# Moving a feed-forward prologue into the last slots of a state-space scan

## The chip, the cores and the metric

One core of a Trainium2 chip runs the whole layer in one launch. The metric is the device time of one execution in microseconds (us). The engines are TensorE (PE, with its weight loads as PEld), VectorE (DVE), ScalarE (ACT), GpSimd (POOL) and SyncE (SP), which here only issues DMAs. They run apart from each other and meet at semaphores.

## The reference, cut to what matters

```python
h = W_eff[x]                                   # 2048 tokens, 512 wide, 64 trained rows added to the table
h = h + mixer(_layernorm(h))                   # state-space scan, 48 heads, 4 sequences of 512
h = h + ffn(_layernorm(h))
# mixer: ys from the scan and the convolution; then
y = _rms(y, inner_norm_w) * silu(z)            # over 3072 channels
out = x + y @ out_proj_w.T
# ffn, three times the same linear layer:
def _linear_bit(x, w, g):
    xq = _act_quant(_rmsnorm(x, g))            # per token: scale to 127 by the largest value, round
    wq = _ternary_quant(w)                     # s = mean|w|; round(tanh(w / s)) * arctanh(s)
    return xq @ wq.T
ffn = _linear_bit(silu(_linear_bit(x, w1, g1)) * _linear_bit(x, w2, g2), w3, g3)
```

The mean square of `y` runs over all 3072 channels. So the kernel sums the output projection over all heads without the root, and multiplies each token's row by the root `r` at the end. With the normalised input (`resid`) added this is `h1`, the input of the feed-forward part's layer norm.

## The kernel before

The kernel has three parts, each a block of five engine programs with a barrier behind it. `front` gathers the rows, writes `resid` to memory and makes the step sizes. `mixer` takes the 48 heads in 12 groups of 4. Each group runs 16 slots, one for each tile of 128 tokens: 4 sequences (`i`) of 4 chunks (`q`). `ffn` takes the 16 tiles one after another.

A **slot** `s` of the scan does, on each engine in this order:

- PE: the projection of slot `s + 4` (`p_proj`, none from slot 12 of the last group on), the output projection of slot `s - 2` (`p_o`, L768), the scan's product `p_y` (L816, L818) and the state's `p_s` (L832).
- ACT: the decay matrix of slot `s + 1` from the row `cum_row` (L881 to L889), `x_dec` (L897), then `g_hi` and `sq` of slot `s - 1` (L903, L906).
- DVE: `gate` of slot `s - 1` (L1032), the mask on `m_t` (L1067), `acc` += `p_o` (L999), `y` (L1085), `c_dec` of slot `s + 1` from `e_row` (L1094), `h_next` (L1101).
- POOL: sums of squares in `y_acc` (L1138), `g_lo` (L1143), `h_dec` (L1159).
- SP: the next rows into the single buffers `cum_row` (L677) and `e_row` (L694), each once its readers are done.

Slots 16 and 17 stand only behind the last group and finish `gate`, `p_o` and `acc`. Beside the scan each group turns one twelfth of the feed-forward weights into ternary numbers: four pieces of 512 columns, through `stage` (tanh on ACT, L868), `piece` (rounded on DVE, L987) and a store to `tern_scratch` (L667).

**The prologue of `ffn`** follows the barrier. SP loads 16 tiles of `resid`, four ahead, with the 8 ternary pieces of `w1` and `w2` between them (L1280, L1287), then `w3`. PE sums `y_acc` over partitions (L1348). DVE makes the 16 tokens' roots `r` by a chain of small steps (`newton_rsqrt`, L70 to L75), then `h1` of each tile (L1464) and its statistics (L1468), then mean and variance (L1473 to L1481) with a second chain, then prepares tiles 0 and 1 (L1499 to L1519): product with the gain, largest value, scale. ACT quantises them (L1376), PE turns them over (L1314), ACT copies them out (L1389).

**A body** `t` of `ffn` runs four column blocks: PE multiplies `w1` and `w2` (`p_w`, L1333), ACT applies silu (`sw`, L1411), DVE multiplies (`ff_h`, L1569), POOL multiplies by `g3` (`u`, L1440). Between them DVE walks a chain of small steps for tile `t - 1`, prepares tile `t + 2`, and writes the result of tile `t - 3`. At its end ACT quantises tile `t + 2` and the hidden row of tile `t - 1` (L1376, L1383). The first thing in the next body on DVE is the largest value of the hidden row (L1532), which needs all of POOL's four products. The order of the work is written out by hand on each engine; a semaphore count stands for each step.

## Time and profile before

| | us |
|---|---|
| median of 3 runs (lowest, highest) | 1591.76 (1585.24, 1592.78) |
| the profiled execution's own time | 1590.37 |
| its span, first to last instruction | 1588.6 |
| DVE busy in the span | 1292.9 |
| PE busy | 1446.8 |
| ACT busy | 1183.9 |
| POOL busy | 543.6 |

Most of the span is the scan. The page cuts the span in 40 slices of 39.7 us; slices 33 and 34 hold the change from `mixer` to `ffn`. There the strip of PE falls from 9 to 3 and then 4 tenths, DMA rises from 4 to 9 and 5, and the clock granted to TensorE is 7 tenths in both, against 9 in nearly all others. The share of an engine over the whole span says little here: the change touches some 26 us before the barrier, 43 us behind it, and the first six bodies.

### The profile page before, as it was taken

The numbers are of one execution on the slowest core, as the hardware profiler recorded it, in microseconds if no ns is written. First come the engines' busy times: TensorE is split into PE (matmuls) and PEld (weight loads), VectorE is DVE, ScalarE is ACT, GpSimd is POOL, SyncE is SP. The second block draws the span as 40 slices with busy tenths as digits, with TensorE's granted clock in tenths as the row PEclk, the third lists the DMA queues.
The fourth block names the chain that finished last, engine by engine and source line by source line (L and its number), as shares of the span: only waits on it lengthen the run. The fifth ranks groups of instructions, "written<-read, shape, count | busy, mean of one in ns | idle before, by whom it ended". The sixth has DMA issues, their size and how long they took to land. (4 is left out here: it accounts for less than half of the span.)

```text
span 1588.6 us, 29547 instructions
## 1 busy us (share of the span) xinstructions
PE 1446.8 (91%) x8726; PEld 1047.2 (66%) x8726; DVE 1292.9 (81%) x2776; ACT 1183.9 (75%) x2900; POOL 543.6 (34%) x641
## 2 busy tenths in 40 slices
PE   6765899999999999999999999999999993489998
PEld 2554667777777777777777777777777772144443
DVE  7433688898988988888988888989889886788885
ACT  2444988788888888788787787887887871388886
POOL 6320223333333333333333333333333331254442
PEclk6887999999999999999999999999999997799999
DMA  4136653334344443434433344343433435300000
GB/s 139 40 95 236 200 164 122 123 119 122 119 128 126 126 116 125 123 118 131 116 124 124 119 123 125 116 127 113 134 117 125 121 103 187 138 14 21 20 20 34
DMA packets 101557, 182.44 MB, mean 115 GB/s; under 512 B 16304, under 2 KB 25776, under 8 KB 99696
## 3 DMA queue, kind: packets, MB, share of 16 engines
q1 hardware_dynamic: 100128, 176.47, 35.4%
q0 software_dynamic: 1280, 4.20, 0.9%
q8 instruction: 68, 1.11, 0.3%
q14 instruction: 81, 0.66, 0.1%
HBM read 164.76 MB, written 15.86 MB: 114 GB/s over the span
## 5 line engine op out<-in xcount | busy, mean ns | idle before, releaser
L768 PE MATMUL p_proj<-x_hi,wi_hi 128*128 128x512 f32 x768 | 239.8, 434 | 25.8 <-DVE wi_lo L959 13.1
L881 ACT ACTIVATE m_t<-cum_row,cum_col 128x128 f32<-128x128 f32 x768 | 244.3, 391 | 15.5 <-DMA cum_row<-cum_scratch 8.1
L1143 POOL TENSOR_TENSOR g_lo<-gate,g_hi 128x256 fp32r<-128x256 f32 x192 | 147.6, 769 | 223.7 <-issue 109.7
L1050 DVE SCALAR_TENSOR_TENSOR conv<-p_proj,half,conv 128x511 f32<-128x511 f32 (+2 forms) x288 | 214.9, 746 | 7.9 <-ACT conv L916 1.1
L768 PE MATMUL p_proj<-x_lo,wi_hi 128*128 128x512 f32 x768 | 211.5, 397 | 0.0
L768 PE MATMUL p_proj<-x_hi,wi_lo 128*128 128x512 f32 x768 | 211.0, 396 | 0.0
L768 PEld LDWEIGHTS p_proj<-x_hi,wi_hi 128*128 128x128 f32 x768 | 139.5, 191 | 66.0 <-DVE conv L1054 19.2
L1094 DVE TENSOR_TENSOR c_dec<-e_row,c_t 128x512 f32<-128x512 f32 x192 | 132.4, 689 | 60.6 <-DMA e_row<-ecum_scratch 59.9
L1159 POOL TENSOR_TENSOR h_dec<-h_next,e_row 128x256 f32<-128x256 f32 x96 | 84.1, 876 | 275.1 <-DVE h_next L1101 275.1
L1138 POOL TENSOR_TENSOR y_acc<-y_acc,sq 128x256 f32<-128x256 f32 x178 | 130.9, 735 | 115.2 <-ACT sq L906 108.0
L768 PEld LDWEIGHTS p_proj<-x_lo,wi_hi 128*128 128x128 f32 x768 | 145.3, 189 | 35.2
L768 PEld LDWEIGHTS p_proj<-x_hi,wi_lo 128*128 128x128 f32 x768 | 144.7, 188 | 35.2
L1067 DVE TENSOR_TENSOR m_t<-m_t,cb 128x512 f32<-128x512 f32 x192 | 137.9, 718 | 26.4 <-ACT e_last L889 25.6
L897 ACT ACTIVATE x_dec<-x_tok,e_last 128x64 f32<-128x64 f32 x576 | 151.4, 333 | 0.0
L818 PE MATMUL p_y<-m_t,x_tok 128*64 128x128 f32 x1536 | 149.9, 273 | 0.0
L1440 POOL TENSOR_TENSOR u<-ff_h,g 128x512 f32<-128x512 f32 x64 | 95.7, 1505 | 148.1 <-DVE ff_h L1569 147.6
L1333 PE MATMUL p_w<-tern,q_t 128*128 128x512 bf16 x512 | 119.4, 382 | 15.6 <-DVE ff_h L1569 11.9
L937 ACT ACTIVATE th_x<-conv 128x512 f32<-128x512 f32 x96 | 60.4, 629 | 97.0 <-DVE conv L1054 96.8
L999 DVE TENSOR_TENSOR acc<-acc,p_o 128x512 f32<-128x512 f32 x178 | 120.9, 679 | 13.1 <-PE p_o L768 12.4
L768 PE MATMUL p_o<-wo_hi,g_hi 128*128 128x512 f32 x384 | 122.5, 400 | 4.2 <-DVE acc L999 3.8
L885 ACT ACTIVATE m_t<-m_t 128x512 f32<-128x512 f32 x192 | 121.5, 633 | 6.1
L816 PE MATMUL p_y<-c_dec,h_next 128*64 128x128 f32 x1152 | 119.8, 286 | 5.7 <-DVE h_next L1101 5.7
(194 smaller groups left out, 2897.9 us busy)
## 6 DMA issues: line engine op xcount, KB each, us to landing
...
```

Source lines behind the costliest of these rows:

```text
L768: last = pe.matmul(out, w[c], x[c], start=(p == 0 and c == 0 and not begun), stop=(p == len(passes) - 1 and c == len(w) - 1 and not more))
L816: pe.matmul(to, state[:, h, :], c_dec[:, h, :], start=True, stop=False)
L818: last = pe.matmul(to, x_tok[:, i % 2, q, h * HEAD:(h + 1) * HEAD], m_t[:, s % 2, h, :], start=False, stop=True)
L881: ins = act.activation(m_t[:, (s + 1) % 2, h, :], cum_row[:, h, :], ACT.Relu, scale=-1.0, bias=cum_col[:, at, h:h + 1])
L885: act.activation(m_t[:, (s + 1) % 2, :, :], m_t[:, (s + 1) % 2, :, :], ACT.Exp, scale=-1.0).then_inc(e_done, 1)
L897: ins = act.activation(x_dec[:, h, :], x_tok[:, i % 2, q, h * HEAD:(h + 1) * HEAD], ACT.Identity, scale=e_last[:, s % 2, h:h + 1])
L999: dve.tensor_tensor(k["acc"][:, t, :], k["acc"][:, t, :], p_o[:, :], ALU.add).then_inc(acc_done, 1)
L1050: dve.scalar_tensor_tensor(out=cv[:, back:], in0=p_proj[j % 2][:, 0:SEQ - back], scalar=half[:, 6 * j + tap:6 * j + tap + 1], in1=cv[:, ba ...
L1067: dve.tensor_tensor(m_now, m_now, k["cb"][:, (s + 1) % SLOTS, :].unsqueeze(1).to_broadcast([P, GH, P]), ALU.mult).then_inc(m_done, 1)
L1094: dve.tensor_tensor(c_dec[:, :, :], e_row[:, :, :], k["c_t"][:, at].unsqueeze(1).to_broadcast([P, GH, P]), ALU.mult).then_inc(cdec_done, 1)
L1138: pool.tensor_tensor(k["y_acc"][:, at], k["y_acc"][:, at], parts[j], ALU.add).then_inc(sqa_done, 1)
L1143: pool.tensor_tensor(g_lo[:, (s - 1) % 2, :, :], gate[:, :, :], g_hi[:, (s - 1) % 2, :, :], ALU.subtract).then_inc(glo_done, 1)
```

## The change

Memory: `x_hi` and `x_lo` (64 KB of each partition) and `wi_hi` and `wi_lo` (16 KB) now lie where `tern`, `ff_resid`, `g12`, `u12`, `q12` and `q_t` lie too. The last projection reads them in slot 11 of the last group. Two scratch tiles of `front` move with them.

In the last group (`LAST`):

- SP, slot 12: the last `cum` row and the last two `ecum` rows go to free parts of `conv` and `z2`, all at once. Then `resid` of tiles 0 to 3, `g12`, eleven ternary pieces of 512 KB, `resid` of tiles 4 to 7 between them, and the first half of the twelfth.
- PE, slot 12: sums of squares of tiles 0 to 9. After slot 17: those of tiles 10 to 15, and the turned tile 0.
- DVE, slot 12: the roots `r` of tiles 0 to 9. Slot 13: three steps for `ath`. Slots 15 and 16: statistics of tiles 0 to 3; slot 16 also their mean and variance and the preparation of tile 0. Slot 17: preparation of tile 1. The last two ternary pieces go straight to `tern`.
- ACT, slots 13 and 14: `acc` of tiles 0 to 3 times `r`. Slot 15: the logarithm in `ath`. After slot 17: tile 0 quantised and copied, tile 1 quantised.
- POOL, slots 14 and 15: `resid` added to tiles 0 to 3.

In `ffn` the prologue is gone. POOL makes `h1` of tiles 4 to 7 first (multiply, then add), and two more tiles at the head of each of bodies 1 to 4. DVE has, at the end of body 0, the statistics and the norm of tiles 4 to 7; of body 1, the roots of tiles 10 to 15; of bodies 2 to 5, two tiles' statistics each; of body 5 also the norm of tiles 8 to 15.

```diff
@@ mixer, SP @@
+            def load_late_rows():
+                wait(sp, y_done, 16, LAST, 12)
+                sp.dma_start(cum_of(LAST, 15).rearrange("p h c -> p (h c)"),
+                             d["cum"][15, LAST * GH * P:GROUPS * GH * P].partition_broadcast(P)).then_inc(late_cum, 16)
+                wait(sp, gate_done, 16, LAST, 12)
+                for i in range(2):
+                    sp.dma_start(z2[:, 0, i, :], d["ecum"][14 + i, LAST * GH * P:GROUPS * GH * P].partition_broadcast(P)
+                                 ).then_inc(late_e[i], 16)
+            def load_feed_forward():
+                each = WCOLS // 2
+                sp.wait_ge(proj_done, 16 * GROUPS)
+                sp.dma_start(k["resid"][:, 0:4, :], ...
+                for w in range(2):
+                    sp.dma_start(k["g12"][:, w, :], d["g12"][w].partition_broadcast(P)).then_inc(k["g12_in"], 16)
+                sp.wait_ge(piece_stored, 16 * (4 * LAST + 2))
+                for i in range(LAST):
+                    sp.dma_start(k["tern_f"][:, i * each:(i + 1) * each], d["tern"][i]
+                                 ).then_inc(k["up_in"] if i < 8 else k["down_in"], 16)
+                    if i == 7:
+                        sp.dma_start(k["resid"][:, 4:8, :], ...
...
@@ mixer, PE @@
+                if g == LAST and s == 12:
+                    pe.wait_ge(mean_step, 4 * 3)
+                    square_sums(0, 10)
...
+            pe.wait_ge(tail, 1)
+            square_sums(10, TILES)
+            pe.wait_ge(k["q12_done"], 2)
...
@@ mixer, ACT @@
+            def times_root(t):
+                act.wait_ge(tail, 12)
+                wait(act, acc_done, 16, LAST, t + 1)
+                act.activation(k["acc"][:, t, :], k["acc"][:, t, :], ACT.Identity, scale=k["r"][:, t:t + 1]
+                               ).then_inc(scaled, 1)
...
+            quantised(0)
+            act.wait_ge(k["qt_done"], 1)
+            act.activation(k["q_t"][:, 0, :, :], ...
+            quantised(1)
...
@@ mixer, DVE @@
+            def last_slots(s):
+                if s == 12:
+                    dve.wait_ge(y_summed, 1)
+                    mean_square(slice(0, 10))
+                    dve.wait_ge(tail, 1)
+                    newton_rsqrt(dve, tail, 1, k["r"][:, 0:10], k["v"][:, 0:10], k["tmp"][:, 0:10])
...
+                if s == 16:
+                    for t in range(2, 4):
+                        statistics(t)
+                    dve.wait_ge(k["ln_step"], 4)
+                    layer_norm(dve, k, k["ln_step"], 4, range(4), 0)
...
+                    for step in range(7):
+                        prepare_inputs(dve, k, 0, step)
+                if s == 17:
+                    dve.wait_ge(y_summed, 2)
+                    mean_square(slice(10, TILES))
+                    for step in range(7):
+                        prepare_inputs(dve, k, 1, step)
...
@@ mixer, POOL @@
+                if g == LAST and s in (14, 15):
+                    pool.wait_ge(k["resid_in"][0], 16)
+                    for t in range(2 * (s - 14), 2 * (s - 14) + 2):
+                        pool.wait_ge(scaled, t + 1)
+                        pool.tensor_tensor(k["acc"][:, t, :], k["acc"][:, t, :], k["resid"][:, t, :], ALU.add
+                                           ).then_inc(k["h1_done"], 1)
...
@@ ffn, POOL @@
+            residuals(4, 8)
             pool.wait_ge(g3_loaded, 16)
...
+                if isinstance(t[0], int) and 1 <= t[1] <= 4:
+                    if t[1] > 1:
+                        pool.wait_ge(roots, 11)
+                    residuals(6 + 2 * t[1], 8 + 2 * t[1])
...
@@ ffn, DVE @@
+            def late_tiles(body_no):
+                if body_no == 1:
+                    newton_rsqrt(dve, roots, 0, k["r"][:, 10:], k["v"][:, 10:], k["tmp"][:, 10:])
+                tiles = ((4, 5, 6, 7), (), (8, 9), (10, 11), (12, 13), (14, 15))[body_no]
+                for t in tiles:
+                    statistics(t)
+                if body_no in (0, 5):
+                    dve.wait_ge(k["ln_step"], ln_steps)
+                    ln_steps = layer_norm(...)
-            for t in range(TILES):
-                dve.wait_ge(resid_in[t % AHEAD], 16 * (t // AHEAD + 1))
-                dve.scalar_tensor_tensor(out=h1[:, t, :], in0=h1[:, t, :], scalar=r[:, t:t + 1],
-                                         in1=resid[:, t % AHEAD, :], op0=ALU.mult, op1=ALU.add).then_inc(h1_done, 1)
...
```

How the rows stand on three engines. First DVE from the end of slot 12 of the last group, before (`p_s` is the state's new part, `piece` a ternary piece):

```order
L1101 TENSOR_TENSOR h_next<-h_dec,p_s 128x256
L1032 TENSOR_TENSOR gate<-y,z 128x256
L1067 TENSOR_TENSOR m_t<-m_t,cb 128x512
L987 TENSOR_SCALAR piece<-stage 128x512
L999 TENSOR_TENSOR acc<-acc,p_o 128x512
```

and now, in the changed kernel's line numbers (`p_mean` holds the sums of squares, `ff_r` is the root `r`):

```order
L1291 TENSOR_TENSOR h_next<-h_dec,p_s 128x256
L1171 TENSOR_SCALAR ff_v<-p_mean 128x10
L72 TENSOR_SCALAR ff_tmp<-ff_v 128x10
L73 TENSOR_SCALAR ff_r<-ff_tmp 128x10
L75 TENSOR_TENSOR ff_tmp<-ff_r 128x10
L76 SCALAR_TENSOR_TENSOR ff_tmp<-ff_tmp,ff_v 128x10
L77 SCALAR_TENSOR_TENSOR ff_r<-ff_tmp,ff_r 128x10
...
L1222 TENSOR_TENSOR gate<-y,z 128x256
L1257 TENSOR_TENSOR m_t<-m_t,cb 128x512
L1135 TENSOR_SCALAR tern<-stage 128x512
```

Twelve small steps (the three of L75 to L77 stand three times) have moved ahead of slot 13's `gate`. Then DVE from slot 15's `y` to the first product of `ffn`, now (before, `gate` and two `acc` stood there, and all else behind the barrier):

```order
L1275 SCALAR_TENSOR_TENSOR y<-conv,d_chan,p_y 128x128 x2
L1176 BN_STATS ff_stats<-acc 128x6 x2
L1222 TENSOR_TENSOR gate<-y,z 128x256
L1147 TENSOR_TENSOR acc<-acc,p_o 128x512
L1176 BN_STATS ff_stats<-acc 128x6 x2
L553 BN_AGGR ff_mv<-ff_stats 128x2 x4
...
L525 SCALAR_TENSOR_TENSOR u<-acc,ff_minus_mean,g 128x512 x2
L531 TENSOR_REDUCE size<-u 128x2
...
L1147 TENSOR_TENSOR acc<-acc,p_o 128x512
L1171 TENSOR_SCALAR ff_v<-p_mean 128x6
L525 SCALAR_TENSOR_TENSOR u<-acc,ff_minus_mean,g 128x512 x2
```

Statistics and preparation now stand between the last three rows of the scan, and slot 17's `acc` stands behind the preparation of tile 0. Last, POOL from slot 14 to body 1 of `ffn`, now:

```order
L1330 TENSOR_TENSOR y_acc<-y_acc,sq 128x256 x2
L1335 TENSOR_TENSOR g_lo<-gate,g_hi 128x256
L1358 TENSOR_TENSOR acc<-acc,ff_resid 128x512 x2
L1335 TENSOR_TENSOR g_lo<-gate,g_hi 128x256
L1358 TENSOR_TENSOR acc<-acc,ff_resid 128x512 x2
...
L1595 TENSOR_SCALAR acc<-acc,ff_r 128x512 x4
L1599 TENSOR_TENSOR acc<-acc,ff_resid 128x512 x4
L1615 TENSOR_TENSOR u<-ff_h,g 128x512 x4
L1595 TENSOR_SCALAR acc<-acc,ff_r 128x512 x2
L1599 TENSOR_TENSOR acc<-acc,late_resid 128x512 x2
L1615 TENSOR_TENSOR u<-ff_h,g 128x512 x4
```

The additions of slot 14 stand ahead of slot 15's `g_lo`, and in `ffn` each body's four products `u` stand behind two late tiles (in body 0 behind four).

## Rows read from the trace of the kernel before

**Rows 1.** Busy time by stage: from:to length, engines, clock, DMA share, GB/s.

```profile
1302.00:1328.80 26.80, 17.10 (x105) 10.76 (x103) 15.31 (x32) 14.03 (x43) 10.33 (x14) 0.94 0.24 79
1328.80:1372.00 43.20, 6.02 (x44) 4.90 (x45) 33.81 (x92) 3.88 (x6) 0.00 (x0) 0.54 0.79 279
1452.00:1504.00 52.00, 48.45 (x292) 24.08 (x291) 45.10 (x117) 42.32 (x49) 24.59 (x17) 1.00 0.05 21
```

**Rows 2.** Timeline: start, us, engine, line, operation, and idle time before with its releaser.

```profile
1327.90 0.69 DVE L999 TENSOR_TENSOR acc<-acc,p_o 128x512 f32<-128x512 f32 x1 [1.75 <-PE p_o L768]
1328.88 3.65 PEld L1348 LDWEIGHTS p_out<-one_col,y_acc 128*128 128x128 f32 x32 [1.44 <-issue]
1370.72 4.97 PE L1333 MATMUL p_w<-tern,q_t 128*128 128x512 bf16 x16 [1.21 <-ACT q_t L1389]
1374.61 0.69 ACT L1411 ACTIVATE sw<-p_w,deq 128x512 f32<-128x512 f32 x1
```

**Rows 3.** Chain that ended last, in order of time, in the prologue.

```profile
1331.30 7.75 DMA ff_resid<-resid_scratch
...
1358.76 0.60 DVE ff_stats L1471
1359.39 1.18 DVE ff_mv L1473 x16
1360.59 0.19 DVE ff_v L1478
...
1363.18 0.19 DVE ff_rn L75
...
1363.59 1.43 DVE u L1499 x2
...
1367.09 1.34 ACT q L1376 x2
```

**Rows 4.** Timeline of slots 12 to 16 of the last group.

```profile
1305.38 0.70 PE L832 MATMUL p_s<-x_dec,b_tok 128*128 128x256 f32 x2 [1.28 <-ACT x_dec L897]
...
1308.83 0.77 DVE L1032 TENSOR_TENSOR gate<-y,z 128x256 f32<-128x256 f32 x1 [0.34 <-issue]
...
1309.53 0.68 DVE L1067 TENSOR_TENSOR m_t<-m_t,cb 128x512 f32<-128x512 f32 x1
...
1314.69 0.67 POOL L1159 TENSOR_TENSOR h_dec<-h_next,e_row 128x256 f32<-128x256 f32 x1 [3.76 <-DVE h_next L1101]
...
1314.80 1.11 DVE L1067 TENSOR_TENSOR m_t<-m_t,cb 128x512 f32<-128x512 f32 x1
...
1318.67 0.69 DVE L1094 TENSOR_TENSOR c_dec<-e_row,c_t 128x512 f32<-128x512 f32 x1 [1.65 <-DMA e_row<-ecum_scratch]
...
1323.01 0.42 DVE L1032 TENSOR_TENSOR gate<-y,z 128x256 f32<-128x256 f32 x1
```

**Rows 5.** Groups by line: busy us, mean ns, idle before (front; whole; last, 1410 to 1540).

```profile
L193 POOL TENSOR_TENSOR xs<-xs,norm_row 128x512 f32<-128x512 f32 x16 | 20.5, 1297 | 29.4 <-PE p_xt L310 26.8 <-ACT xs L220 2.5
L198 POOL TENSOR_SCALAR resid<-acc,root,shift 128x512 f32<-128x512 f32 x16 | 13.9, 872 | 8.3 <-DMA resid_scratch<-resid 8.3
L1376 ACT ACTIVATE q<-u,scale 128x512 f32<-128x512 f32 x32 | 21.3, 714 | 42.3 <-DVE scale L1519 42.3
L1440 POOL TENSOR_TENSOR u<-ff_h,g 128x512 f32<-128x512 f32 x41 | 62.6, 1535 | 72.0 <-DVE ff_h L1569 71.6
```

**Rows 6.** Timeline of `ffn`: head of body 1, then of body 2.

```profile
1385.57 0.74 DVE L1569 SCALAR_TENSOR_TENSOR ff_h<-p_w,deq,sw 128x512 f32<-128x512 f32 x1
...
1393.91 2.28 DVE L1532 TENSOR_REDUCE size<-u 128x1 f32<-128x2048 f32 x1
...
1397.75 0.75 DVE L1569 SCALAR_TENSOR_TENSOR ff_h<-p_w,deq,sw 128x512 f32<-128x512 f32 x1 [1.37 <-ACT sw L1411]
```

**Rows 7.** Busy time by stage as in Rows 1, around the first products of `ffn`.

```profile
1368.00:1372.00 4.00, 2.31 (x12) 1.25 (x13) 3.33 (x7) 1.49 (x3) 0.00 (x0) 0.50 0.00 0
...
1376.00:1384.00 8.00, 6.52 (x36) 3.20 (x37) 6.39 (x12) 5.22 (x8) 5.93 (x4) 1.00 0.01 2
```

More of the change, by code:

```diff
@@ L586, in mixer, with cum_of, e_of, wait_cum @@
         cleared = sem("cleared")
+        LAST = GROUPS - 1
+        late_cum, late_e = sem("late_cum"), [sem(f"late_e{i}") for i in range(2)]
+        y_summed, tail, scaled = sem("y_summed"), sem("tail"), sem("scaled")
+        def cum_of(g, s):
+            return conv[:, 0, 0, :].rearrange("p (h c) -> p h c", h=GH) if (g, s) == (LAST, 15) else cum_row[:, :, :]
+        def e_of(g, s):
+            return (z2[:, 0, s - 14, :].rearrange("p (h c) -> p h c", h=GH) if g == LAST and s >= 14
+                    else e_row[:, :, :])
+        def wait_cum(eng, g, s):
+            if (g, s) == (LAST, 15):
+                eng.wait_ge(late_cum, 16)
+            else:
+                wait(eng, cum_in, 16, g, s + 1, 16)
+        def wait_e(eng, g, s):
+            if g == LAST and s >= 14:
+                eng.wait_ge(late_e[s - 14], 16)
+            else:
+                wait(eng, e_in, 16, g, s + 1, 16)
+        def tern_piece(i):
+            at = (GROUPS // 3 - 1) * WCOLS + i * PIECE
+            return k["tern"][:, 2, at:at + PIECE]
         SIZE_SLOTS = (-4, -3, -2, -1, 0, 1, 2, 3, 5, 6, 8, 9)
@@ L880, in body @@
                     for h in range(GH):
-                        ins = act.activation(m_t[:, (s + 1) % 2, h, :], cum_row[:, h, :], ACT.Relu, scale=-1.0,
+                        ins = act.activation(m_t[:, (s + 1) % 2, h, :], cum_of(g, s + 1)[:, h, :], ACT.Relu, scale=-1.0,
                                              bias=cum_col[:, at, h:h + 1])
@@ L985, in round_piece @@
                 wait(dve, tanh_done, 4, g, i + 1)
-                wait(dve, piece_stored, 4, g, i, 16)
-                dve.tensor_scalar(piece[:, :], stage[:, i % 2, 0:PIECE], MAGIC, -MAGIC, ALU.add, ALU.add
+                if g == LAST and i >= 2:
+                    dve.wait_ge(proj_done, 16 * GROUPS)
+                else:
+                    wait(dve, piece_stored, 4, g, i, 16)
+                dve.tensor_scalar(tern_piece(i) if g == LAST and i >= 2 else piece[:, :], stage[:, i % 2, 0:PIECE], MAGIC, -MAGIC, ALU.add, ALU.add
                                   ).then_inc(piece_done, 1)
@@ L1430, in _, with residuals @@
         def _(pool):
+            def residuals(first, last):
+                pool.wait_ge(resid_in[first // 4], 16)
+                for t in range(first, last):
+                    pool.tensor_scalar(h1[:, t, :], h1[:, t, :], k["r"][:, t:t + 1], None, ALU.mult).then_inc(scaled, 1)
+                for t in range(first, last):
+                    pool.wait_ge(scaled, t - 3)
+                    src = k["resid"][:, t, :] if t < 8 else late_resid[:, t - 8, :]
+                    pool.tensor_tensor(h1[:, t, :], h1[:, t, :], src, ALU.add).then_inc(h1_done, 1)
+            residuals(4, 8)
             pool.wait_ge(g3_loaded, 16)
@@ L1581, in result @@
                                          in1=h1_of(t), op0=ALU.mult, op1=ALU.add).then_inc(res_done, 1)
-            for t in range(2):
-                for step in range(7):
-                    prepare((0, t), step)
             def body(t):
```

255 lines of the change are left out of this document (159 added, 96 removed).

## The prediction

> **What bounds the kernel now.** I read the page's strips first, for where the engines fall off: slices 33 and 34, which hold the step from scan to `ffn`. Then the table by stage, to see what each stage is short of [rows 1]. In the scan's last slots (1302 to 1328.8) no engine is full: DVE 15.3 of 26.8 us, ACT 14.0, PE 17.1. In the prologue (1328.8 to 1372) PE works 6.0 of 43.2 us and DVE 33.8, while DMA runs at 0.79 of its time. In the bodies DVE has 45.1 of 52 us, PE 48.5, both near full, and POOL 24.6. The timeline gives the length of the prologue: the scan's last operation ends at 1328.6, the first product of `ffn` starts at 1370.7, the first `sw` at 1374.61 [rows 2]. The chain of waits tells why [rows 3]: 7.8 us for the first `resid` tiles, two more such waits, DVE's passes over 16 tiles, chains of small steps, and two preparations one after another.
>
> So the change takes a stretch of 46.0 us (1328.6 to 1374.6) in which PE idles. It puts part of it into slots that have room, part behind slot 17, part into bodies that have almost none.
>
> **Prices.** Statistics 0.60 a tile; aggregation 1.18/16 = 0.074; a small step (1363.18 + 0.19 - 1360.59)/14 = 0.20 [rows 3]. So roots (11 steps) cost 2.2, a norm of four tiles (4 aggregations, 14 steps) 3.1, a norm of eight 3.4. A preparation is 3.5 (1363.59 to ACT's start at 1367.09), two quantising passes 1.34 [rows 3]. On POOL a 128x512 add is 1.3, a multiply by a column 0.87; ACT's pass with a scale is 0.71 [rows 5].
>
> **The last slots, DVE first.** Slot 12: PE's 20 products for the sums take 20/32 of 3.65 = 2.3 us [rows 2], from the end of `p_s` at 1306.1 on [rows 4]. DVE's twelve steps (2.4) start at 1308.5, so `gate` goes from 1308.8 [rows 4] to 1311.0. Behind it wait ACT's `g_hi` and the tanh, then ACT's own two root passes (1.4), which hold up the next decay matrix, `x_dec` and `sq`. I get slot 14's `y` at 1318.6, 2 us late. There the late rows pay: `c_dec` of slot 15 waited 1.65 us for its row and ran at 1318.67 [rows 4]; now the row is there, and it runs at 1319.1. Of the 2.4 us added, 2 are given back. Slot 15: ACT's passes over tiles 2 and 3 (1.4) delay the last tanh, and POOL's order decides the rest: `y_acc` 1.5 (two adds of half the width), `g_lo`, two adds 2.6 to 3.0, so tile 1's `h1` is ready at 1323.8 and tiles 2 and 3 at 1327.5. Slot 15's two statistics end at 1325.2, and slot 16's `gate` runs then instead of at 1323.0 [rows 4].
>
> Slot 16 on DVE: tile 3's statistics end at 1328.1, the norm 3.1 and one step for `ath` bring 1331.5, the preparation of tile 0 1335.0. Slot 17: `acc` 0.7, a step 0.2, and the preparation of tile 1 behind ACT's first quantising (1336.4): 1339.9. ACT's second quantising 1.4: 1341.3. The barrier took 0.3 (1328.59 to 1328.88 [rows 2]), so `ffn` starts at 1341.6. The logarithm (ACT, slot 15) lies under DVE's statistics.
>
> **The first `sw`.** Before, it came 3.9 us after the first product, with ACT busy in between; the 16 products took 4.97 [rows 2]. Eight alone take 2.5 to 3.9; I take 3.5, since they are the slower half, at the low clock (0.50 before the products, 1.00 four us into them [rows 7]). First `sw` at 1345.1 against 1374.6: a gain of 29.5. The second `sw` gains a little less, since PE still runs low then: 29.3.
>
> **The late tiles in the bodies.** DVE's additions stand at a body's end, before the hidden row's largest value. What hides them is DVE's wait for the first `sw`: 1.37 us at the head of body 2 and the like later [rows 6], next to nothing in body 1, where `ff_h` followed within 0.1. Body 0: 4 x 0.6 + 3.1 = 5.5. Body 1: 2.2 less 1.4 = 0.8. Bodies 2 to 4: 1.2 under 1.4, nothing. Body 5: 1.2 + 3.4 - 1.4 = 3.2. Sum 9.5. Without that cover it would be 5 x 1.4 = 7 more.
>
> POOL: tiles 4 to 7 take 4 x 0.87 + 4 x 1.3 = 8.7, with body 0's products (4 x 1.5) behind them: done 15 after the barrier. DVE needs them 17.6 after it: 3.5 to the first `sw`, 8.7 to the end of body 0 (1385.57 less 2.28 for the maximum, less 1374.61 [rows 2, 6]), 5.5 for the late tiles. So this costs nothing. A body lasts 12.7 us (41 products of POOL, four a body, in 130 us [rows 5]). Bodies 1 to 4 need 4 x 1.5 + 2 x 0.87 + 2 x 1.3 = 10.4 of it, so nothing either.
>
> **DVE beside POOL.** `m_t` took 0.68 alone and 1.11 where POOL's `h_dec` had begun 0.11 us before it, and ended just 0.55 after POOL did; `gate` stretched from 0.42 to 0.77 in the same way [rows 4]. Now POOL is busy much more while DVE's operations with two inputs in memory run: ten `u` in bodies 0 to 4 and four in slots 14 to 16. The bounds are nothing (they miss each other) and a whole add (1.3) at each, 18 us. I take 14 x 0.5 x 0.43 = 3.0, by the one stall seen, at half of them.
>
> The Trainium skill (SBUF — State Buffer, section "Who interferes with whom") says that a VectorE instruction with two SBUF inputs and a GpSimd instruction that reads SBUF exclude each other for a whole instruction, and that whichever starts first blocks the other. Our row agrees in kind (0.43 us at a GpSimd operation of 0.67). If every one of the 14 met a fresh add, that rule would make 18 us of my 3, and the gain almost nothing; nothing else here rests on it.
>
> **Transfers.** From slot 12 on, about 1305, SP issues 1.25 MB for the scan, then 8.3 MB. The prologue moved 279 GB/s at a share of 0.79 [rows 1], so about 350 when full: all landed by 1332, the eight pieces that the first product needs by 1327. That is 14 us early. Inside the scan nothing is loaded behind them. Cost nothing.
>
> **Sum.** 29.3 - 9.5 - 3.0 = 16.8. The profiled execution took 1590.4 (span 1588.6 and 1.8 around it), which makes 1573.6; it stands 1.4 under the median of 1591.8. So the median is forecast at 1575.
>
> **The rivals.**
> 1. POOL becomes the one that is waited for. For it: in the bodies its products take 1.54 on average where 1.3 is the plain price [rows 5], so they are already stretched. If all take 1.85, body 0 needs 4 x 0.87 + 8 x 1.85 = 18.3 against 17.6, and each of bodies 1 to 4 needs 6 x 1.85 + 2 x 0.87 = 12.8, just full, and a stall or two of DVE comes on top: 6 us more, 1581. Against it: 2 us of slack in each body at today's price.
> 2. The bodies swallow more. The table leaves DVE 6.9 us of 52 idle [rows 1], 1.7 a body; and the stalls may miss. Without the 3.0 and with 3 less in bodies and slots: 1569. Against it: DVE's order is fixed, and body 0's 5.5 us have no wait beside them.
> 3. Slower than before: PE's clock. It was at its low level (1.2 GHz, 0.50) after 43 us almost without work, and at its high one 4 us into the first products [rows 7]. Now body 1 begins with 5 us in which PE waits for DVE. PE is busy 48.5 of 52 us at the high level [rows 1], 11.8 a body; at half the clock it is up to twice that, and the body 10 us longer (an estimate, less what overlaps). Two such bodies eat the gain, three make 1604. Against it: the clock stood at 1.00 through bodies 0 and 1, with PE busy 6.5 of 8 us.
> 4. The change doesn't do what it says: the pieces come late and PE waits for them. Each us beyond 14 of delay costs one; with DMA at a third of its rate 1585.
>
> **How the numbers follow.** Forecast 0.60 (1570 to 1580), rival 1 0.20 (1581), rival 2 0.12 (1569), rival 3 0.04, rival 4 0.04. What a measurement can tell from no change is 0.5%, 8 us. Faster by over 0.5% (under 1583.8): forecast, rival 2 and nearly all of rival 1, 0.88. Within: the rest of rival 1 and rival 4, 0.07. Slower: rival 3 and a little of the stalls' upper bound, 0.05. The range takes in rivals 1 and 2 and half of the unknown stalls: 1565 to 1584.
>
> **What would show each step.** PE's first `p_w` at about 1342 in the trace, the scan's last DVE `gate` near 1325 rather than 1323, and no wait for `e_row` behind slot 13. Tile 3's statistics waiting for POOL's add, not for ACT. The first `ff_h` of body 1 comes 16.5 us after the first `sw`, where it was 11.0 [rows 2, 6]. From body 6 on, bodies of 12.7 us as now. POOL never the last one waited for in bodies 1 to 4; if DVE waits for POOL's `u` there, rival 1 is right. Longer `u` and `gate` on DVE, by about 3 us in all. The forecast is wrong if `ffn` starts after 1350, or if bodies 0 to 5 last over 18 us more than before.

## The result and the profile after

| | before | after |
|---|---|---|
| median (lowest, highest) of 8 runs | 1591.66 (1585.24, 1595.65) | 1584.20 (1580.44, 1587.94) |
| ratio, 95% interval | | 0.9949 [0.9931, 0.9968] |
| the profiled execution's span | 1588.6 | 1580.7 |

The change gains 7.5 us (by the ratio 5.1 to 11.0) where 16.8 were forecast, and the time stands 0.2 us above the range's upper end. Faster was right, since the interval lies below 1; the size was not. By the forecast's own mark for faster (under 1583.8, chance 0.88) the median falls just into the band within 0.5%, which had 0.07.

The first half went as forecast. The timeline of after, around the step into `ffn`, answers to [rows 2] and to the last row of [rows 4]:

```profile
1325.82 0.42 DVE L1222 TENSOR_TENSOR gate<-y,z 128x256 f32<-128x256 f32 x1
...
1335.32 1.33 ACT L1002 ACTIVATE q<-u,scale 128x512 f32<-128x512 f32 x2 [8.32 <-DVE scale L543]
...
1341.97 9.45 PE L1503 MATMUL p_w<-tern,q_t 128*128 128x512 bf16 x32 [4.23 <-PEq L575]
...
1345.58 0.69 ACT L1571 ACTIVATE sw<-p_w,deq 128x512 f32<-128x512 f32 x1 [2.45 <-PE p_w L1503]
```

`gate` of slot 16 at 1325.8 (forecast 1325.2), ACT's first quantising at 1335.3 (1335.0), the first product at 1342.0, the first `sw` at 1345.6 (1345.1, before 1374.6). PE waits 4.2 us at the barrier for ACT's second quantising, which stands behind DVE's chain, and not for pieces. At this point the change is 29.0 us ahead, with 29.5 forecast. Of these 0.7 us were there already at slot 12's `h_next`, where the change begins, and belong to the scan's own variation; from there on the lead is 28.3. The stage table, by the columns of [rows 1], shows where the lead goes:

```profile
1301.50:1341.84 40.34, 23.83 (x141) 17.76 (x140) 30.29 (x83) 20.70 (x52) 15.05 (x19) 0.76 0.73 261
1341.84:1345.58 3.74, 3.61 (x9) 1.31 (x10) 0.00 (x0) 1.28 (x1) 3.74 (x3) 0.50 0.78 265
1345.58:1365.91 20.33, 9.92 (x48) 4.21 (x46) 17.41 (x33) 8.15 (x11) 18.71 (x14) 0.84 0.28 107
1365.91:1381.09 15.18, 10.01 (x40) 4.08 (x40) 11.99 (x40) 6.39 (x8) 6.08 (x4) 0.74 0.00 1
```

The third row runs from the first `sw` to body 1's `size` (the hidden row's largest value). It lasts 20.3 us, 18.7 of them with POOL at work; before it was 8.6. The fourth is body 1, 15.2 where it was 10.7, at a clock of 0.74. DVE's timeline in the third row (start, us, operation) is the main reading of this document:

```profile
1349.31 1.74 DVE L1654 SCALAR_TENSOR_TENSOR u<-acc,ff_minus_mean,g 128x512 f32<-128x512 f32 x1
1350.97 0.74 DVE L1724 SCALAR_TENSOR_TENSOR ff_h<-p_w,deq,sw 128x512 f32<-128x512 f32 x1
1351.63 1.10 DVE L1654 SCALAR_TENSOR_TENSOR u<-acc,ff_minus_mean,g 128x512 f32<-128x512 f32 x1
...
1354.55 0.56 DVE L1662 TENSOR_SCALAR top<-size,ff_rn 128x2 f32<-128x2 f32 x1
1355.15 1.18 DVE L1667 TENSOR_TENSOR deq<-top,ath 128x2 f32<-128x2 f32 x1
1356.25 0.15 DVE L1671 RECIPROCAL scale<-top 128x2 f32<-128x2 f32 x1
1356.44 1.12 DVE L1674 TENSOR_SCALAR scale<-scale,ff_rn 128x2 f32<-128x2 f32 x1
1357.47 2.46 DVE L1626 BATCH_NORM_STATS2 ff_stats<-acc 128x6 f32<-128x512 f32 x4
...
1360.38 0.61 DVE L556 TENSOR_SCALAR ff_v<-ff_mv 128x4 f32<-128x4 f32 x1
...
1361.90 1.20 DVE L73 TENSOR_SCALAR ff_rn<-ff_tmp 128x4 int32<-128x4 int32 x1
1363.13 1.18 DVE L75 TENSOR_TENSOR ff_tmp<-ff_rn 128x4 f32<-128x4 f32 x1
1364.34 0.16 DVE L76 SCALAR_TENSOR_TENSOR ff_tmp<-ff_tmp,ff_v 128x4 f32<-128x4 f32 x1
```

A step over 128x4 numbers takes 0.16 us, and 1.20 beside POOL. Below, an instruction is called **held** where it takes longer than elsewhere and ends with a POOL instruction beside it. POOL's own timeline gives the partners. Its last line stands in body 1:

```profile
1341.84 6.19 POOL L1595 TENSOR_SCALAR acc<-acc,ff_r 128x512 f32<-128x512 f32 x4 [12.54 <-POOLq L575]
1348.00 5.86 POOL L1599 TENSOR_TENSOR acc<-acc,ff_resid 128x512 f32<-128x512 f32 x4
1353.82 4.94 POOL L1615 TENSOR_TENSOR u<-ff_h,g 128x512 f32<-128x512 f32 x4
1358.74 3.10 POOL L1595 TENSOR_SCALAR acc<-acc,ff_r 128x512 f32<-128x512 f32 x2
1361.82 2.47 POOL L1599 TENSOR_TENSOR acc<-acc,late_resid 128x512 f32<-128x512 f32 x2
...
1374.35 1.83 POOL L1615 TENSOR_TENSOR u<-ff_h,g 128x512 f32<-128x512 f32 x1 [2.25 <-DVE ff_h L1724]
```

The adds of tiles 8 and 9 (1361.82 to 1364.29) cover exactly L73 and L75, and the next step is at 0.16 again. DVE's overlong operations in body 0 exceed their plain durations by 6.5 us: 1.4 at the two `u`, 5.1 at seven small steps. The multiply, forecast at 0.87, takes 1.55. Over bodies 0 to 5 the excess is 9.0 us: 2.4 at three of the twelve `u`, 6.6 at eleven small steps. Part of it lies under waits that were there anyway.

Body 1's cost is seen on PE, ACT and DVE:

```profile
1369.19 5.95 PE L1503 MATMUL p_w<-tern,q_t 128*128 128x512 bf16 x16 [12.45 <-DVE ff_h L1724]
```
```profile
1372.80 0.69 ACT L1571 ACTIVATE sw<-p_w,deq 128x512 f32<-128x512 f32 x1 [12.73 <-PE p_w L1503]
```
```profile
1373.52 0.75 DVE L1724 SCALAR_TENSOR_TENSOR ff_h<-p_w,deq,sw 128x512 f32<-128x512 f32 x1 [2.17 <-ACT sw L1571]
```

PE waits 12.5 us for DVE, its clock falls to its low level (0.50, 1.2 GHz, from about 1360 to 1374), and the next 16 products take 5.95 us where body 1 of before had them at 3.6. So DVE waits 2.2 us for `sw` behind its own delay.

### The profile page after: what moved, and what is told of

Read it like the earlier page. It is cut to its first block and busy times, and to the rows that moved or that the text cites. A ratio compares the mean times of both kernels' runs of the same rounds, so it can differ in the third digit from the quotient of the medians.

```text
span 1580.7 us, 29601 instructions
## 1 busy us (share of the span) xinstructions
PE 1447.8 (92%) x8726; PEld 1050.5 (66%) x8726; DVE 1295.1 (82%) x2800; ACT 1184.2 (75%) x2904; POOL 582.4 (37%) x669
## 3 DMA queue, kind: packets, MB, share of 16 engines
q8 instruction: 68, 1.11, 0.3%
## 5 line engine op out<-in xcount | busy, mean ns | idle before, releaser
L1503 PE MATMUL p_w<-tern,q_t 128*128 128x512 bf16 x512 | 125.5, 396 | 33.9 <-DVE ff_h L1724 27.1
L870 PE MATMUL p_o<-wo_hi,g_lo 128*128 128x512 f32 x384 | 121.4, 397 | 2.8 <-POOL g_lo L1335 2.8
```

Of the source, the lines that this page charges most:

```text
L870: last = pe.matmul(out, w[c], x[c], start=(p == 0 and c == 0 and not begun), stop=(p == len(passes) - 1 and c == len(w) - 1 and not more))
L1503: last = pe.matmul(p[n % 2][:, :], q_t[:, t[1] % 2, w * KT + c, :], tern[:, w, at:at + DIM], start=(c == 0), stop=(c == KT - 1))
```

## The experiments

Every run is read by the same marks, since the scan's length varies by some us from one execution to the next: the first `sw`, then the start of each body's `size` on DVE. A row comes from one profiled execution. Lengths in us from the timelines ("0" is first `sw` to body 1):

| run | 0 | 1 | 2 | 3 | 4 | 5 | 6 | first `sw` to last `size` |
|---|---|---|---|---|---|---|---|---|
| before | 8.57 | 10.73 | 12.55 | 12.54 | 12.55 | 12.66 | 12.80 | 195.7 |
| after | 20.33 | 15.18 | 14.17 | 13.25 | 12.98 | 16.22 | 13.23 | 218.0 |
| e1_quiet_pool | 14.94 | 14.64 | 13.64 | 12.57 | 12.54 | 16.21 | 14.23 | 211.4 |
| e2_no_late | 9.04 | 10.72 | 14.51 | 12.54 | 12.55 | 12.59 | 12.80 | 197.4 |
| e3_warm_gap | 20.34 | 12.93 | 15.29 | 13.26 | 12.97 | 16.22 | 14.26 | 217.9 |
| e4_dve_first | 16.10 | 14.40 | 15.37 | 13.25 | 12.97 | 16.22 | 14.30 | 215.2 |
| e5_split | 9.40 | 16.35 | 14.15 | 13.27 | 13.25 | 16.65 | 13.23 | 208.9 |
| e6_forms | 18.12 | 14.56 | 15.84 | 13.22 | 12.55 | 16.22 | 14.38 | 217.5 |
| e7_warm_all | 20.39 | 12.92 | 13.94 | 13.25 | 12.98 | 16.21 | 13.23 | 215.5 |
| e8_split_warm | 9.23 | 16.36 | 13.95 | 13.26 | 13.25 | 16.66 | 14.46 | 209.8 |
| e9_split_two | 9.51 | 16.37 | 14.43 | 13.05 | 13.06 | 16.23 | 13.22 | 208.5 |
| e10_paced | 9.50 | 16.37 | 13.92 | 12.77 | 12.78 | 16.45 | 14.05 | 208.5 |
| e12_paced_start | 10.80 | 16.36 | 13.76 | 12.79 | 12.77 | 16.46 | 13.96 | 209.5 |

From body 7 on the changed kernels agree within 0.1 us a body; before is 0.35 longer in body 7 and 0.1 in each of 9, 11 and 13. The first four ran on one chip (before there 1594.44), the next four on another (1591.68), e9 to e11 on a third (1590.83), and e12 in a later session of its own, in which before took 1597.31.

Body 6 follows TensorE's clock. At its head PE waits 4.4 us for DVE in after, behind the norm of tiles 8 to 15. In before and e2, which have no such norm, the clock stays at 1.00 and the body lasts 12.8 us. It stands at 0.50 for 3.4 us of the body in after, e5, e7 and e9 (13.2 us), and for 6.8 us in e1, e3, e4, e6, e8, e10 and e12 (14.0 to 14.5 us). What decides between the two these runs don't show, so a difference of 1 us at body 6 is no merit or fault of an edit.

**e1_quiet_pool: POOL's late work on one column.**

```diff
-pool.tensor_scalar(h1[:, t, :], h1[:, t, :], k["r"][:, t:t + 1], None, ALU.mult)
+pool.tensor_scalar(h1[:, t, 0:1], h1[:, t, 0:1], k["r"][:, t:t + 1], None, ALU.mult)
-pool.tensor_tensor(h1[:, t, :], h1[:, t, :], src, ALU.add)
+pool.tensor_tensor(h1[:, t, 0:1], h1[:, t, 0:1], src[:, 0:1], ALU.add)
```

> POOL's late multiplies and adds of tiles 4 to 15 in ffn touch one column instead of 512, so those tiles' h1 is not computed; every wait and every DVE step stays. Theory A (DVE operations are held up while POOL's 128x512 operations run): the steps that took 1.1 to 1.2 us in bodies 0 and 1 fall back to 0.2, the bodies up to the sixth lose about 7 us of their 22, and the median falls from 1584 to about 1577. Theory B (PE's clock fell to the low level in the 12.5 us gap before body 1, and that is what costs): a gap of 6 us or more stays, the clock falls all the same, and at most 2 us are gained. Theory C (the late work on DVE is what costs, POOL beside it costs nothing): no change, 1584.

Measured (POOL's adds and multiplies of tiles 4 to 15 touch one column, so those rows of `h1` are not the layer's): 1582.57, ratio 0.9914 [0.9885, 0.9942]. Body 0 is 5.4 us shorter, the late steps are plain again:

```profile
1361.69 0.18 DVE L1667 TENSOR_TENSOR deq<-top,ath 128x2 f32<-128x2 f32 x1
...
1365.71 0.17 DVE L73 TENSOR_SCALAR ff_rn<-ff_tmp 128x4 int32<-128x4 int32 x1
1365.91 0.16 DVE L75 TENSOR_TENSOR ff_tmp<-ff_rn 128x4 f32<-128x4 f32 x1
```

Bodies 1 to 5 give 2.2 more. Body 6 is 1.0 longer, at a lower clock. So POOL's late work costs 7.6 us in bodies 0 to 5, by the instructions that it holds on DVE and by what follows from them: body 1 gains 0.5 although nothing is held there, since PE's wait ahead of it is 6.9 us and not 12.5. With body 6 it is 6.6 by the marks, where about 7 were expected; the medians' distances to before differ by 4.4.

**e2_no_late: all late work left out** (`h1`, roots, statistics and norms of tiles 4 to 15; POOL's and DVE's; two memsets stand in for the norm's results).

```diff
-residuals(4, 8)
-    residuals(6 + 2 * t[1], 8 + 2 * t[1])
-    late_tiles(t[1])
```

> All late work in ffn is left out on POOL and on DVE (tiles 4 to 15 get no root, no residual, no norm). What is left is the scan with its changed last slots and bare bodies. If the forecast's 29 us up to the first sw were right and all that was lost was lost in late work, by A, B or C alike, the bodies run as in the kernel before and the median is 1591.7 - 29 = 1562 to 1563. If the scan itself or the later bodies had become slower through the new places in memory, it stays above 1566.

Measured: 1565.80, ratio 0.9809 [0.9773, 0.9846], 30.4 us by the ratio (25 to 36) and 28.6 by the medians. That fits the lead of the first `sw`, 29 us, kept to the end: the forecast's first term holds. Of its bodies only body 2 is slow, by 2 us, 1.5 of them in seven products at PE's low clock (0.67 from 1372 to 1376):

```profile
1373.42 3.19 PE L1503 MATMUL p_w<-tern,q_t 128*128 128x512 bf16 x7 [1.06 <-DVE ff_h L1721]
```

**e3_warm_gap: 50 products that nothing reads, in body 1's gap.**

```diff
+if isinstance(t[0], int) and t[1] == 1 and n == 1:
+    for _ in range(50):
+        pe.matmul(p_o[:, :], q_t[:, 1, 0, :], tern[:, 0, 0:DIM], start=True, stop=True)
```

> 50 extra products into the unused bank p_out stand on PE behind body 1's second column block, where PE waited 12.5 us; they take 11 to 12 us and change no result. Theory B: the clock stays at the high level, eight products take 1.9 instead of 3.4 us in bodies 1 and 2, and 3 to 4 us are gained: 1580 to 1581. Theory A or C: DVE sets the pace there, at most 1 us.

Measured: 1586.21, ratio 0.9953 [0.9932, 0.9973], no gain. Body 1 is 2.3 shorter, bodies 2 and 6 are 1.1 and 1.0 longer. The clock now stays up in body 1, but at the falls in bodies 2 and 6, which after has too, it is low for 6.8 us where after has 3.4.

**e4_dve_first: `h1` and statistics of tiles 4 to 7 on DVE, in its wait at the head of `ffn`.**

```diff
+for t in range(4, 8):
+    dve.scalar_tensor_tensor(out=h1[:, t, :], in0=h1[:, t, :], scalar=k["r"][:, t:t + 1],
+                             in1=k["resid"][:, t, :], op0=ALU.mult, op1=ALU.add)
+for t in range(4, 8):
+    statistics(t)
-residuals(4, 8)                                   # POOL
```

> h1 of tiles 4 to 7 and their statistics move to DVE's head of ffn, where it waited 6.2 us for the first sw; POOL does nothing for them. 4 x 0.66 + 4 x 0.6 = 5.0 us stand in that wait, of which 0.7 stick out. Theory A: body 0 keeps only the norm of four tiles, 3.1 us, without stalls; body 0's cost falls from 11.8 to about 4, the gap on PE to 5, and the median to 1575 to 1576. Theory C without A: 4.5 of the 5.5 us are hidden, 1580. Theory B adds 2 to 3 to either if the shorter gap keeps the clock high.

Measured: 1583.85, ratio 0.9922 [0.9898, 0.9946]. Body 0 is 4.2 shorter, not more, because POOL, free of tiles 4 to 7, still starts on tiles 8 and 9 beside DVE's norm. DVE's and POOL's timelines:

```profile
1361.84 1.19 DVE L75 TENSOR_TENSOR ff_tmp<-ff_rn 128x4 f32<-128x4 f32 x1
1363.06 1.18 DVE L76 SCALAR_TENSOR_TENSOR ff_tmp<-ff_tmp,ff_v 128x4 f32<-128x4 f32 x1
```
```profile
1361.75 2.48 POOL L1599 TENSOR_TENSOR acc<-acc,late_resid 128x512 f32<-128x512 f32 x2
```

**e5_split: e4, with POOL's residuals one body later and the norm inside body 1.**

```diff
-if isinstance(t[0], int) and 1 <= t[1] <= 4:      # POOL
-    residuals(6 + 2 * t[1], 8 + 2 * t[1])
+if isinstance(t[0], int) and 2 <= t[1] <= 5:
+    residuals(4 + 2 * t[1], 6 + 2 * t[1])
+if isinstance(t[0], int) and t[1] == 1 and n == 1:   # DVE, behind product(t, 1)
+    ln_steps = layer_norm(dve, k, k["ln_step"], ln_steps, range(4, 8), 4)
```

> Tiles 4 to 7 get h1 (one DVE instruction each) and statistics in DVE's wait at the head of ffn, as in the earlier run; their norm (4 aggregations, 14 steps, about 3.1 us) stands in body 1 between the second and third product, where DVE waited 2.0 us for sw; POOL's residuals of tiles 8 to 15 stand one body later (bodies 2 to 5), so none meets DVE's small steps at the end of body 0. Theory A (what costs is DVE's late work at a place without a wait, made dearer by POOL beside it): first sw to body 1 about 9.7 us (16.1 in the run where only the head was used, 9.0 with no late work), body 1 about 12 instead of 14.4, body 2 14.5, so body 3 starts 36 to 37 us after the first sw (45.9 before this), and the time is 6 to 9 us under the changed kernel's. Theory B (PE's clock decides): the gap of PE is gone, so the products of body 1 run at the high level too, and the gain is the same or larger; body 2 would tell: over 14 if the clock still falls there. Theory C (the late DVE work costs its full length wherever it stands): only the stalls go, 3 us under the run with the head alone.

Measured: 1575.96, ratio 0.9895 [0.9866, 0.9924], the forecast 6 to 9 us under after (8 by the medians' distance to before, 9.1 by the marks). Body 0 came as expected (9.4). Body 1 did not: 16.35 where 12 was expected. The norm there (4.0, with one step held at 1.11) and the roots of tiles 10 to 15 (2.2) make 5.6 us more than the body has in before, nearly their full length. DVE's 2.0 us wait for `sw` in e4 was not there to take them: it had been made by the gap that is now gone. So half of theory C: place removes stalls and uses waits that are real, but does not create any.

**e6_forms: POOL's multiply in four forms.**

```diff
+if t == 7:   pool.tensor_scalar(h1[:, t, :], h1[:, t, :], r, None, ALU.mult)
+elif t == 6: pool.tensor_scalar(apart[:, :], h1[:, t, :], r, None, ALU.mult)
+elif t == 5: pool.tensor_scalar(h1[:, t, :], h1[:, t, :], r, 0.0, ALU.mult, ALU.add)
+else:        pool.tensor_scalar(h1[:, t, :], h1[:, t, :], r, zero_col[:, 0:1], ALU.mult, ALU.add)
```

> Prices the multiply on POOL that took 1.55 us where 0.87 was forecast. In the changed kernel's place tile 4 takes a form with two operations and two columns in place, tile 5 two operations with a constant, tile 6 one operation into another buffer, tile 7 the changed kernel's form, tiles 8 to 15 two operations and two columns. If the form decides, tiles 4 and 5 take 0.87 and tiles 6 and 7 1.55; if writing in place decides, tile 6 alone takes 0.87; if DVE beside it decides, all of tiles 4 to 7 take 1.3 to 1.55, since DVE is idle there none should. Time: if the form decides POOL works 7 us less in all, and body 0's stalls on DVE fall by 1 to 3 us, since they end with POOL's adds; without it no change.

```profile
1343.41 0.77 POOL L1604 TENSOR_SCALAR acc<-acc,ff_r,zero_col 128x512 f32<-128x512 f32 x1
1344.16 0.69 POOL L1602 TENSOR_SCALAR acc<-acc,ff_r 128x512 f32<-128x512 f32 x1
1344.82 1.57 POOL L1600 TENSOR_SCALAR apart<-acc,ff_r 128x512 f32<-128x512 f32 x1
1346.38 1.56 POOL L1598 TENSOR_SCALAR acc<-acc,ff_r 128x512 f32<-128x512 f32 x1
```

The form decides: with a second operation 0.69 to 0.77, with one 1.56, in place or not. My 0.87 came from the two-operation form of [rows 5]. The time is 1582.63, ratio 0.9934 [0.9912, 0.9957]: body 0 is 2.2 shorter, body 2 is 1.7 and body 6 1.2 longer, with PE's clock low for 6.8 us in each where after has 3.4, and bodies 1 and 4 give 1.0 back, so 0.5 us in all.

**e7_warm_all: products that nothing reads, also before the first ones and at the end of body 1.**

```diff
+idle_products(9)      # before tile 1's transposes, scan part
+idle_products(10)     # behind them
+for _ in range(50):   # body 1, behind n == 1;  20 more behind n == 3
+    pe.matmul(p_o[:, :], q_t[:, 1, 0, :], tern[:, 0, 0:DIM], start=True, stop=True)
```

> The changed kernel with products that nothing reads: 9 before and 10 behind tile 1's transposes at the end of the scan part, 50 in PE's gap of body 1, 20 at the end of body 1. They keep TensorE at work. Theory B (the clock): the first 16 products take 1.9 instead of 3.7 us and the first sw comes 1.2 us sooner, the second ff_h 0.6 sooner, body 1 is 2.2 us shorter (as in the run with the 50 alone), and body 2's first 8 products take 1.9 instead of 3.4, so that the 1.1 us lost there does not come: 3 to 5 us under the changed kernel. Theory A: the clock is worth less than 1.5 us, since DVE's work sets the bodies.

Measured: 1580.16, ratio 0.9936 [0.9911, 0.9960]. Bodies 1 and 2 are 2.5 us shorter together, body 6 is as in after, and the row of the table is 2.5 shorter. The clock in the fourth row of the stage table of after was 0.74; here it is 1.00 (one of the rows):

```profile
1366.00:1370.00 4.00, 3.68 (x21) 1.82 (x22) 3.41 (x12) 0.72 (x2) 3.20 (x3) 1.00 0.02 4
```

At the start the first `sw` comes 0.77 us behind ACT's table load, where after had 2.45 (1.7 us sooner, 1.2 expected):

```profile
1342.65 0.69 ACT L1584 ACTIVATE sw<-p_w,deq 128x512 f32<-128x512 f32 x1 [0.77 <-PE p_w L1510]
```

So PE's clock costs the changed kernel about 2.5 us inside bodies 1 and 2 and 1.7 before them. The 2.5 is a net figure: body 2's steps on DVE exceed their plain durations by 3.0 us here and by 1.8 in after. Before starts its products at the low clock too [rows 7], so the 1.7 are no loss of the change. The intervals of the two ratios overlap; the 4 us are shown by the timelines.

**e8_split_warm: e5 and e7 together** (the same edits, with 15 products in the gap).

> Both: the late work as in the split run, and products that nothing reads (9 and 10 at the end of the scan part, 15 in body 1's gap, 20 at its end). If the two costs are apart, it is 2 to 4 us under the split run and 9 to 12 under the changed kernel; if the clock only fell because of DVE's gap, nothing is gained over the split run beyond the first products' 1.2 us.

Measured: 1575.99, ratio 0.9900 [0.9869, 0.9932], the same as e5. Its clock is 1.00 through bodies 1 and 2, and they are only 0.2 shorter than in e5: with DVE's gap gone, the low clock lies under DVE's work. Body 6 is 1.2 longer, at the longer fall of the clock. The start gained nothing. PE idled 2.5 us behind the 10 products, and the clock was back at 0.50 from 1344 to 1346.

**e9_split_two: e5 with the two-operation multiply.**

```diff
-pool.tensor_scalar(h1[:, t, :], h1[:, t, :], k["r"][:, t:t + 1], None, ALU.mult)
+pool.tensor_scalar(h1[:, t, :], h1[:, t, :], k["r"][:, t:t + 1], 0.0, ALU.mult, ALU.add)
```

> The split run with POOL's multiply written with a second operation (add of zero), which took 0.69 us in place of 1.56 in the run that priced the forms. POOL has 8 x 0.87 = 7 us less to do in bodies 2 to 5. Theory A (every POOL instruction that runs beside DVE's operations with inputs in memory can stall one of them, and one u of 1.8 us stood beside them in each of bodies 2 to 4): the residuals end 1.7 us sooner, beside the hidden row's maximum rather than beside u, so bodies 2 to 5 are each 0.5 to 1 us shorter, 2 to 4 us under the split run. If only DVE's own instructions count: no change.

Measured: 1574.39, ratio 0.9887 [0.9869, 0.9905]. Bodies 3 to 5 are 0.2, 0.2 and 0.4 shorter, less than the 0.5 to 1 expected, and body 2 is 0.3 longer. Body 2's `u` is held less (1.27 us for 1.80 in e5). In bodies 3 to 5 no `u` was held in e5 either, against what was expected; what is held there are two small steps beside POOL's multiplies. The fast form holds them at 0.46 and 0.45 us, the slow one in e5 at 0.46 and 0.65.

**e10_paced: e9, and POOL waits for the last body's statistics.**

```diff
+if t[1] > 2:
+    pool.wait_ge(k["ln_step"], LN_FIRST + 18 + 2 * t[1])
```

> The same, and in bodies 3 to 5 POOL's residuals also wait for the statistics at the end of the body before, so they run beside the hidden row's maximum (2.28 us, 0.0 of stall seen) and not beside DVE's steps with two or four columns (0.46 to 1.3 us where 0.16 to 0.23 is the plain price). Theory A: another 0.5 us a body, 1 to 2 us under the run without this wait. Rival: the later start pushes POOL's products of the next body, and with them the residuals' end beside u: 0 to 1 us slower.

Measured: 1572.88, ratio 0.9883 [0.9864, 0.9902]. In e9 the step `scale` at the end of body 2 took 0.45, here 0.22, since POOL now starts 0.2 us behind the next `size`, not 2.6 before it:

```profile
1383.67 0.22 DVE L1673 TENSOR_SCALAR scale<-scale,ff_rn 128x2 f32<-128x2 f32 x1
1383.92 1.28 DVE L1626 BATCH_NORM_STATS2 ff_stats<-acc 128x6 f32<-128x512 f32 x2
1385.12 2.27 DVE L1686 TENSOR_REDUCE size<-u 128x1 f32<-128x2048 f32 x1
```
```profile
1385.36 1.36 POOL L1595 TENSOR_SCALAR acc<-acc,ff_r 128x512 f32<-128x512 f32 x2 [2.33 <-issue]
1386.69 2.49 POOL L1599 TENSOR_TENSOR acc<-acc,late_resid 128x512 f32<-128x512 f32 x2
```

Bodies 2, 3 and 4 are 0.5, 0.3 and 0.3 shorter, in the direction of theory A, two of them by less than its 0.5. But the rival came too: POOL's work now ends beside `u`, which is held in each of bodies 3 to 5 (1.25 for 0.74), and body 5 is 0.2 longer. Body 6 is 0.8 longer by its clock, and the last `size` comes at the same distance: nothing in all against e9, whose interval it shares. It is the lowest median of all and, like e5 and e9, better than both kernels (0.9949 for after).

**e12_paced_start: e10, with e7's products around tile 1's transposes only**, 9 and 17.

> The paced run, with products that nothing reads around tile 1's transposes at the end of the scan part only: 9 before and 17 behind. In the run that kept the clock up everywhere the first sw came 2.04 us after ACT's table load, in the changed kernel 3.73; in the run that joined it to the split, with 10 behind, PE stood idle 2.5 us before ffn, the clock fell to its low level, and it was 3.63. With 17 the idle time shrinks to about 1 us. Theory B (the clock prices the first products): sw 2.0 us after the table load, 1.7 us under the paced run in all. Rival: what is saved at the start is lost at a later fall of the clock (body 2 or 6), and the time is the same within 0.5 us; or the barrier waits for the longer row of products and the start comes up to 1 us later.

Measured: 1580.55, ratio 0.9890 [0.9869, 0.9910], where before took 1597.31: the same as e10. The first `sw` came 2.05 us behind the table load, as expected. But body 0 lasted 10.80 for 9.50, since the 5.2 us of late work at DVE's head now end after `sw`. The start's clock was the cover of that work, and only 0.4 us of the 1.7 can be kept.

**e11_probe: contention by itself.** 36 small DVE instructions on scratch columns, at the head of `ffn`, over POOL's work on tiles 4 to 7 (there with two multiplies of each form).

```diff
+for n in range(36):
+    width = (1, 2, 4, 16, 64, 1, 2, 4, 64)[n % 9]
+    if n % 9 < 5: dve.tensor_scalar(b, a, 2.0, None, ALU.mult)
+    else:         dve.tensor_tensor(b, a, a, ALU.mult)
```

> Prices the contention by itself. The changed kernel, with 36 small DVE instructions at the head of ffn, where DVE waits and POOL works on tiles 4 to 7 (two multiplies with one operation, two with two, four adds, some 11 us): one input of 1, 2, 4, 16 and 64 columns, then two inputs of 1, 2, 4 and 64, four times over. Theory A, as the changed kernel's trace has it: with 1 column 0.2 us whatever POOL does; with 2 and more columns, one instruction in each POOL add is held until the add ends (up to 1.2 us). Rival: only instructions with two inputs are held, whatever their width; or both engines share and each DVE instruction is stretched a little. Whether POOL's multiply holds DVE up is open: no case of it was seen; I expect it does.

It took 1591.61 in one run; its length is no matter here. POOL's operations one by one, then DVE's:

```profile
1347.61 0.68 POOL L1596 TENSOR_SCALAR acc<-acc,ff_r 128x512 f32<-128x512 f32 x1
1348.26 1.26 POOL L1601 TENSOR_TENSOR acc<-acc,ff_resid 128x512 f32<-128x512 f32 x1
1349.48 1.26 POOL L1601 TENSOR_TENSOR acc<-acc,ff_resid 128x512 f32<-128x512 f32 x1
1350.70 1.26 POOL L1601 TENSOR_TENSOR acc<-acc,ff_resid 128x512 f32<-128x512 f32 x1
```
```profile
1347.68 0.64 DVE L1747 TENSOR_SCALAR probe_out<-probe_in 128x16 f32<-128x16 f32 x1
1348.36 1.22 DVE L1747 TENSOR_SCALAR probe_out<-probe_in 128x64 f32<-128x64 f32 x1
1349.61 1.15 DVE L1749 TENSOR_TENSOR probe_out<-probe_in 128x1 f32<-128x1 f32 x1
1350.79 1.19 DVE L1749 TENSOR_TENSOR probe_out<-probe_in 128x2 f32<-128x2 f32 x1
...
1354.53 0.81 DVE L1749 TENSOR_TENSOR probe_out<-probe_in 128x1 f32<-128x1 f32 x4
```

Each DVE instruction ends 0.02 to 0.06 us after the POOL instruction beside it, and the next is caught by the next add. Behind POOL's work four of them take 0.81 together. So one POOL add can cost DVE one add's length, whatever the DVE instruction is worth (0.16). Two inputs of one column are held too, against my expectation for one column; no step with one input and one column fell beside an add, so that case stays open here. The fast form of the multiply also holds DVE (0.64); beside the slow form most steps took 0.17, three 0.34 to 0.59.

## Why the prediction was half right

The sum was 29.3 - 9.5 - 3.0 = 16.8. By the marks it is 29.0 - 22.3, unrounded 6.8, at the last body (7.9 in the span; the other 1.1 lies behind the last `size`, where the changed kernels show 17.1 or 18.2 us in one profile or another). The start was right. What failed is what the bodies pay: 22.3 us where 12.5 were forecast, above all the term for DVE beside POOL. The prediction's own sign of being wrong came: bodies 0 to 5 last 22.5 us more than before, over its mark of 18. Step by step:

1. **Start of `ffn`: right.** 29.0 for 29.3 to 29.5 (28.3 from slot 12 on). DVE's marks in slots 13, 16 and 17 came within 0.7 us of the forecast. Slot 14 and `h1` of tiles 0 to 3 on POOL came 1.1 to 1.5 us sooner than forecast, which did not reach the end. `gate` of slot 15 did take 1.43 us beside POOL's adds of tiles 0 and 1; it cost nothing at the end, since slot 16 came on time. e2 keeps the 29 us.
2. **Late tiles in the bodies, 9.5: about 12.** Body 0: 5.9 for 5.5 (e1 less e2), and 0.5 for first products that came slower (e2 less before). Bodies 1 and 2: 2.5 for 0.8, as the excess over before with the clock held up (3.6, e7) less what POOL's share brings there (1.1, after less e1). The roots' 2.2 us found no wait to lie in. Bodies 3 and 4: nothing without POOL (e1), as forecast. Body 5: 3.6 for 3.2. Body 6 adds 0.4, where the clock is low for 3.4 us. The bodies behind it give 0.7 back; why is open.
3. **DVE beside POOL, 3.0: the step that failed. 7.6** (after less e1 in bodies 0 to 5). I counted 14 long instructions, ten of them `u` in the bodies, and put the small steps at nothing without a reason. The twelve `u` of bodies 0 to 5 exceed their plain time by 2.4 us, near my 3.0; the small steps, which had no term, by 6.6. But a hold lasts as long as POOL's instruction, so a step of 0.16 pays as much as `u`, and DVE's chains run many small steps: in body 0 they make 5.1 of the 6.5 us. The range's end for this term (18) would have held it; the value I took came from the one stall seen, at [rows 4], where POOL's operation was 0.67 long and already under way.
4. **POOL's multiply, 0.87: 1.56,** a term I took from another form. It made POOL's work on tiles 4 to 7 longer than forecast (12.0 for 8.7), so that tiles 8 and 9 met the norm. Alone it is worth 0.5 us in the time (e6).
5. **PE's clock, 0 in the sum: 2.5** (e7). The rival had the mechanism: PE waited 12.5 us in body 1 and the clock fell. Its price of 10 us a body was wrong: the clock was back at 1.00 by 1374, 4.8 us into body 1's products, and low again for only 3.4 us of body 2.
6. **Transfers: nothing,** right. **POOL waited for (rival 1):** DVE's waits behind the barrier are for `sw` and `p_out`, none for POOL. Its figure of 1581 is nearest the result, by another mechanism. Rival 2 had the bodies take less than forecast; they took more.

So 12.2 + 7.6 + 2.5 = 22.3, where 12.5 were forecast: of the 9.8 us between them 4.6 are DVE beside POOL, 2.7 late tiles and 2.5 the clock. Terms 2 and 5 are differences of runs, good to perhaps 0.5 us each, since the clock gives back at one gap what it saves at another.

On the rule that I weighed and set aside: this trace and e11 agree with the Trainium skill (SBUF — State Buffer, section "Who interferes with whom") that two SBUF inputs on VectorE and a GpSimd instruction that reads SBUF exclude each other for a whole instruction. The held instructions of e11 end with POOL's adds, at 1.15 to 1.22 us. The same section says that one-input operations like `tensor_scalar` take both ports in their two-port mode and then contend as well; the held steps of one input (L73 at 1.20, the 128x64 of e11 at 1.22) agree, though no trace here shows the mode that they ran in. I had applied it to the long instructions alone. Its 18 us for 14 long instructions was too much: of the twelve `u` nine took 0.74 (0.94 on average over all). Several of these nine stood beside a POOL product and started first, and then it was POOL's that lasted longer. The `u` of 1374.31 took 0.74, POOL's product of 1374.35 took 1.83 for 1.27. So the one that started first ran at its own pace, and my price left that out.
